# Two-layer mixture-of-experts and ternary feed-forward kernel: order of the last gating, weight loads by matrix, gathers released by a count, ternary units regrouped

### Which function is being tuned?

```python
# x, f: (4, 512, 512), so 2048 tokens of 512 channels
def ffn0(h):                                # 8 experts, top 1, and a shared one
    t = h.reshape(-1, 512)
    logits = t @ router_w
    idx, score = argmax(logits, -1), sigmoid(max(logits, -1))
    ts = t * score[:, None]
    out = 0
    for e in range(8):
        m = (idx == e)[:, None]
        te = where(m, ts, 0)
        out += where(m, (silu(te @ gate_w[e]) * (te @ up_w[e])) @ down_w[e], 0)
    return out + silu(t @ shared_gate_w) * (t @ shared_up_w) @ shared_down_w

def bitlinear(x, w):                        # ternary weights, 8 bit activations
    rms = rsqrt(max(mean(w * w), EPS))
    wq = clip(round(w * rms), -1, 1) / rms
    s = 127 / max(max(abs(x), -1), EPS)
    return (clip(round(x * s), -128, 127) / s) @ wq.T

x = x + ffn0(mix(x, f, f, w0, u0, cond))
x = x + bitlinear(gelu(bitlinear(mix(x, f, f, w1c, u1c, cond), w1)), w2)   # w1 (2048, 512), w2 (512, 2048)
```

### Which lines change?

- The tanh, the gating and the hidden product of the shared part's last step (k = 15) stand one step earlier in the programs of ScalarE and VectorE, ahead of the quotient and of the exponentials of the next chunk.
- Each expert matrix is asked for by itself, once the same matrix of the expert two before has been read by its last tile; the rounds wait for each matrix by itself. SyncE no longer waits for all three before it goes on. Each expert gets one tile at least.
- The gathers wait until the tiles that hold tokens are stored, by a count from the routing table, and no longer for all 23. Their loop holds the gathers only; the products of tiles 2 to 15 follow in a loop of their own. Seven more zero tiles are stored, to `slot_out`.
- Ternary units: two in each of rounds 0 to 7 and four in each of rounds 14 to 17, where there was one in each of rounds 0 to 11 and then two. The loads that add `x` come four per round.
- Before the last copy of the rounds ScalarE calls Gelu once on one column. The first two tiles of the feed-forward are taken in another order.

```diff
     def units_of(s):
-        if s < 12:
-            return [s]
-        if s < 14:
-            return [2 * s - 12, 2 * s - 11]
-        return [u for u in (2 * s - 12, 2 * s - 11) if u < NU]
+        if s < 8:
+            return [2 * s, 2 * s + 1]
+        return list(range(4 * (s - 10), 4 * (s - 9))) if 14 <= s < 18 else []
...
+            one(v_.tensor_scalar(r(1), r(1), 1.0, None, ALU.max))
...
-            st.mark(v_.tensor_scalar(tabi[:, 0, 0:24], tabf[:, 0, 0:24], 48.0, 48.0, ALU.mult, ALU.add))
+            st.mark(v_.tensor_scalar(tabi[:, 0, 0:24], tabf[:, 0, 0:24], 16.0, 16.0, ALU.mult, ALU.add))
...
+            st.mark(v_.tensor_scalar(tabi[:, 3, 0:E], rs[0:1, 2, 0:E], float(NT), None, ALU.add))
+            rc = cmp3[:, 0, 0:3, :].rearrange("p s e -> p (s e)").rearrange("p (a s) -> p a s", a=2)
             st.settle()
+            one(v_.tensor_tensor(out=rc, in0=iota_s[0:1, 0:24].rearrange("p (s a) -> p a s", a=2),
+                                 in1=rs[0:1, 2, E - 1:E].unsqueeze(2).to_broadcast([1, 2, 12]), op=ALU.is_lt))
+            one(v_.tensor_reduce(rs[0:1, 6, 0:2], rc, AX.X, ALU.add))
+            one(v_.tensor_scalar(tabi[:, 2, E:E + 2], rs[0:1, 6, 0:2], 16.0, None, ALU.mult))
...
+                if NCH - 4 <= n < NCH:
+                    for s in range(NT + 2 * (n - NCH + 4), min(NT + 2 * (n - NCH + 4) + 2, NS)):
+                        sp.dma_start(moe_v[s], zero).then_inc(s_zero, 16)
+
+            def matrix(e, m):
+                if e:
+                    sp.wait_ge(s_wl[m], 16 * e)
+                dst = wexp[:, (e % 2) * WE:(e % 2 + 1) * WE].rearrange("p (m k f) -> p m k f", m=3, k=KC)
+                sp.dma_start(dst[:, m], expert_w[e, m]).then_inc(s_wl[m], 16)
...
             for e in range(E):
                 if e == 1:
-                    sp.wait_ge(s_u, NT)
+                    sp.wait_ge(s_g, NT)
                 if e == 2:
                     sp.wait_ge(s_tab, 1)
                 if e >= 2:
-                    tiles = sp.value_load(tabi[0:1, 2, e - 2:e - 1], min_val=1, max_val=NS + 1)
-                    sp.wait_ge(s_eo, tiles)
-                for j in range(3):
-                    if e == 1 and j == 2:
-                        sp.wait_ge(s_down, NT)
-                    sp.dma_start(dst[:, j], expert_w[e, j]).then_inc(s_wl, 16)
-                sp.wait_ge(s_wl, 48 * (e + 1))
+                    sp.wait_ge(s_g, rounds_of(e - 2, 3, NT))
+                matrix(e, 0)
+                if e == 1:
+                    sp.wait_ge(s_u, NT)
+                if e >= 2:
+                    sp.wait_ge(s_u, rounds_of(e - 2, 3, NT))
+                matrix(e, 1)
+                if e == 1:
+                    sp.wait_ge(s_down, NT)
+                if e >= 2:
+                    sp.wait_ge(s_eo, rounds_of(e - 2, 2, 1))
+                matrix(e, 2)
+            for m in range(3):
+                sp.wait_ge(s_wl[m], 16 * E)
+            stored = [sp.value_load(tabi[0:1, 2, E + a:E + a + 1], min_val=16, max_val=16 * 12) for a in range(2)]
+            for a in range(2):
+                sp.wait_ge(s_ost[a], stored[a])
+                sp.sem_inc(s_filled, 1)
...
# gpsimd
                 elif s < NS - 2:
-                    for m in range(2 * (s - 13), min(2 * (s - 12), NT)):
+                    for m in range(4 * (s - 13), min(4 * (s - 12), NT)):
                         add_x(m)
...
             pool.wait_ge(s_resid, 16 * NT)
-            for a in range(2):
-                pool.wait_ge(s_ost[a], 16 * ((NS + 1 - a) // 2))
-            for t in range(NT + 4):
+            pool.wait_ge(s_filled, 2)
+            for t in range(NT + 3):
                 if t < NT:
                     g.indirect_dma_start(resid[:, t * C:(t + 1) * C], None, slot_out[:, :],
...
-                if t >= 4 + 2:
-                    m = t - 4
-                    r = r1tok[:, m * C:(m + 1) * C]
...
+            for m in range(2, NT):
+                r = r1tok[:, m * C:(m + 1) * C]
...
# scalar
-                if FIRST + 5 <= z:
+                if FIRST + 5 <= z < NCH + 3:
                     down_copy(k - 5)
...
-                if 0 <= k < NT:
+                if 0 <= k < NT - 1:
                     gate_tanh(k)
+                if k == NT - 2:
+                    down_copy(k - 4)
+                    gate_tanh(NT - 1)
                 if z == NCH + 3:
                     act.wait_ge(s_scat, 16 * NT)
                     act.wait_ge(s_stat, NU)
                     xe_load(0)
                     xe_load(1)
+                    down_copy(NT - 5)
...
+            a_(sc[:, 0, 15:16], half[:], ACT.Gelu)
             o_copy(NS - 1)
...
             tanh_1(2)
+            q1T_copy(0)
             scaled_1(1)
-            q1T_copy(0)
             tanh_1(3)
...
# tensor: e_gate, e_up and e_down each wait with
+            def e_loaded(s, m):
+                pe.wait_ge(s_wl[m], pe.value_load(tabi[0:1, 0, s:s + 1], min_val=16, max_val=16 * E))
...
-            q1_tr(0)
-            q1_tr(1)
             for t in range(NT + 3):
+                if t < 2:
+                    q1_tr(t)
...
# vector
-                if 0 <= k < NT:
+                if 0 <= k < NT - 1:
                     gate_t(k)
                 if n is not None:
                     invert(n)
-                if 0 <= k < NT:
+                if 0 <= k < NT - 1:
                     hidden(k)
                     if k % 4 == 0:
                         logits(k // 4)
+                if k == NT - 2:
+                    gate_t(NT - 1)
+                    hidden(NT - 1)
                 if n is not None:
                     quotient(n)
...
-                scale_1(t)
-                round_1(t)
+                if t == 0:
+                    scale_1(0)
+            round_1(0)
+            scale_1(1)
+            round_1(1)
```

More of the change, by code:

```diff
@@ L170, in build @@
         score = sb("score", [P, NT])
-        tabi = sb("tabi", [1, 3, 32], I32)
+        tabi = sb("tabi", [1, 4, 32], I32)
         pos = sb("pos", [P, NT], U32)
@@ L246, in build @@
         s_rms = sem("s_rms")
-        s_wl = sem("s_wl")
+        s_wl = [sem("s_wl0"), sem("s_wl1"), sem("s_wl2")]
         s_xe = [sem("s_xe0"), sem("s_xe1")]
@@ L255, in build @@
         s_ost = [sem("s_ost0"), sem("s_ost1")]
+        s_filled = sem("s_filled")
         s_rtr = sem("s_rtr")
@@ L400, in _, with rounds_of @@
                         sp.dma_start(rows_v[s], zero).then_inc(s_zero, 16)
+                if NCH - 4 <= n < NCH:
[6 more added lines that the diff above has]
+                sp.dma_start(dst[:, m], expert_w[e, m]).then_inc(s_wl[m], 16)
+            def rounds_of(e, row, first):
+                return sp.value_load(tabi[0:1, row, e:e + 1], min_val=first + 1, max_val=first + NS)
             for e in range(E):
-                dst = wexp[:, (e % 2) * WE:(e % 2 + 1) * WE].rearrange("p (m k f) -> p m k f", m=3, k=KC)
                 if e == 1:
-                    sp.wait_ge(s_u, NT)
+                    sp.wait_ge(s_g, NT)
                 if e == 2:
@@ L444, in _ @@
                 sp.wait_ge(s_store[a], 16 * NT // 2)
+                sp.wait_ge(s_ost[a], 16 * ((NS + 1 - a) // 2))
         @block.gpsimd
@@ L558, in _ @@
                 if z == NCH + 1:
-                    pool.wait_ge(s_zero, 16 * (NS + 1))
+                    pool.wait_ge(s_zero, 16 * (NS + 1 + E - 1))
                     pool.wait_ge(s_pos, 1)
@@ L590, in _ @@
                                          compute_op=ALU.add).then_inc(s_mo[t % 4], 16)
-                if 3 <= t < NT + 3:
+                if t >= 3:
                     pool.wait_ge(s_mo[(t - 3) % 4], 16 * ((t - 3) // 4 + 1))
                     pool.sem_inc(s_x1, 1)
-                if t >= 4 + 2:
-                    m = t - 4
-                    r = r1tok[:, m * C:(m + 1) * C]
[L599 to L604, removed]
+            for m in range(2, NT):
+                r = r1tok[:, m * C:(m + 1) * C]
+                pool.wait_ge(s_t1, m + 1)
+                if m == 2:
+                    pool.wait_ge(s_y1, 2)
+                st.mark(g.tensor_tensor(out=t1[:, m % 2], in0=t1[:, m % 2], in1=r, op=ALU.mult))
+                st.settle()
+                g.tensor_tensor(out=r, in0=r, in1=t1[:, m % 2], op=ALU.add).then_inc(s_y1, 1)
         @block.scalar
@@ L959, in e_weights @@
                 return pe.value_load(tabi[0:1, 1, s:s + 1], min_val=0, max_val=WE)
+            def e_loaded(s, m):
+                pe.wait_ge(s_wl[m], pe.value_load(tabi[0:1, 0, s:s + 1], min_val=16, max_val=16 * E))
             def e_gate(s):
-                loads = pe.value_load(tabi[0:1, 0, s:s + 1], min_val=48, max_val=48 * E)
                 at = e_weights(s)
-                pe.wait_ge(s_wl, loads)
+                e_loaded(s, 0)
                 pe.wait_ge(s_xeT, s + 1)
@@ L970, in e_up @@
                 at = e_weights(s)
+                e_loaded(s, 1)
                 pe.wait_ge(s_h, NT + s)
@@ L980, in e_down @@
                 at = e_weights(s)
```

(3 more changed lines are left out.)

### Where does the old version spend its time?

One profiled execution on the slowest core, in us unless ns is written; L12 is line 12 of the kernel. 1 busy time (PEld: TensorE's weight loads), 2 busy tenths in 40 slices (PEclk: granted clock), 3 DMA queues, 4 the chain that ended last, 5 costly groups with the idle time before them and its releaser, 6 DMA issues.

```text
span 700.2 us, 6917 instructions
## 1 busy us (share of the span) xinstructions
PE 576.2 (82%) x1838; PEld 269.2 (38%) x1838; DVE 486.1 (69%) x612; ACT 343.1 (49%) x562; POOL 319.9 (46%) x317
## 2 busy tenths in 40 slices
PE   0009929989999949999999999889799808999997
PEld 0004404434444314454545454434344303444442
DVE  4997997999947393999999897011011037999983
ACT  5534635536522313554545463334244328888871
POOL 4773643745534742445454545224133077564200
PEclk9999959999999979999999999999899958999999
DMA  4752442342302455223635377588564075898565
GB/s 154 252 167 81 161 165 89 120 152 92 105 15 100 172 209 215 86 75 118 244 105 209 135 272 259 148 269 244 151 146 105 31 112 98 129 181 148 134 147 135
DMA packets 76837, 103.82 MB, mean 148 GB/s; under 512 B 45440, under 2 KB 45568, under 8 KB 73344
## 3 DMA queue, kind: packets, MB, share of 16 engines
q1 hardware_dynamic: 60624, 66.93, 31.1%
q0 software_dynamic: 9408, 24.12, 14.8%
q10 hardware_dynamic: 6768, 12.32, 5.2%
HBM read 72.43 MB, written 20.71 MB: 133 GB/s over the span
## 4 chain that ended last, share of the span: by engine, by line
PE 49%; issue 15%; DVE 13%; DMA 11%; POOL 8%; ACT 3%; SPq 1%; POOLq 0%; DVEq 0%; ACTq 0%
PE bank L954 19%; PE bank L984 9%; DMA wexp<-in_expert_w_dram 8%; PE bank L1017 7%; PE bank L1026 6%; PE bank L852 3%; PE bank L880 2%; DVE fwd L1057 2%; POOL both L509 2%; DVE fwd L1060 2%; POOL slot_rows L536 2%; POOL both L515 2%; DVE both L1076 2%; DVE region L1095 1%; DVE both L1066 1%
## 5 line engine op out<-in xcount | busy, mean ns | idle before, releaser
L954 PE MATMUL bank<-wexp,work 128*128 x368 | 169.3, 604 | 13.4 <-DMA wexp<-in_expert_w_dram 13.3
L498 POOL TENSOR_TENSOR src<-src,kT 128x512 f32<-128x512 f32 x32 | 41.8, 1305 | 156.2 <-ACT src L623 143.2
L1076 DVE RECIPROCAL both<-both 128x512 f32<-128x512 f32 x32 | 107.1, 3346 | 0.2
L954 PEld LDWEIGHTS bank<-wexp,work 128*128 128x128 f32 x368 | 69.2, 194 | 94.8 <-issue 94.8
L1102 DVE SCALAR_TENSOR_TENSOR work<-work,bank 128x512 f32<-128x512 f32 x39 | 26.7, 684 | 96.7 <-ACT work L641 96.5
L984 PE MATMUL bank<-wexp,work 128*128 x184 | 82.8, 593 | 1.4 <-ACT work L681 1.4
L880 PE MATMUL bank<-wexp,region 128*128 128x512 f32 x128 | 59.8, 613 | 11.2 <-DVE region L1119 9.4
L641 ACT ACTIVATE work<-bank 128x512 f32<-128x512 f32 x39 | 23.3, 596 | 89.0 <-PE bank L954 53.1
L891 PE MATMUL bank<-region,rw 128*32 128x512 f32 x32 | 6.5, 899 | 69.7 <-DVE region L1095 69.7
L1017 PE MATMUL bank<-region,wexp 128*128 128x512 bf16 x256 | 60.3, 389 | 4.2 <-DMA wexp<-wexp 2.6
L919 PE MATMUL bank<-region,wexp 128*128 128x512 f32 x128 | 63.4, 641 | 0.0
(11 more groups left out here) (144 smaller groups left out, 975.6 us busy)
## 6 DMA issues: line engine op xcount, KB each, us to landing
wexp<-in_expert_w_dram SPq DMA_DIRECT2D x24, 1024.0 KB, 8.3
slot_rows<-work SPq DMA_DIRECT2D x24, 256.0 KB, 3.5
work<-slot_rows ACTq DMA_DIRECT2D x23, 256.0 KB, 2.7
slot_out<-work ACTq DMA_DIRECT2D x23, 256.0 KB, 4.5
kT<-in_ft_dram SPq DMA_DIRECT2D x20, 256.0 KB, 2.6
tx<-in_xt_dram SPq DMA_DIRECT2D x16, 256.0 KB, 2.7
work<-in_w1t_dram SPq DMA_DIRECT2D x16, 256.0 KB, 2.8
work<-in_w2t_dram SPq DMA_DIRECT2D x16, 256.0 KB, 3.3
```

The source lines that it names most:

```text
L498: g.tensor_tensor(out=src[:, 1], in0=src[:, 0], in1=kT[:, p], op=ALU.mult).then_inc(s_pre, 1)
L954: last = mm(ps[:, :], xeT[:, s % 2, k, :], wexp[:, bass.ds(at + (m_ * KC + k) * F, F)], start=k == 0, stop=k == KC - 1)
L1076: v_.reciprocal(h_den, h_den).then_inc(s_rec, 1)
```

### How fast was the old version?

| | |
|---|---|
| time, median of 3 runs | 705.72 us (700.89 to 707.06) |
| profiled execution, own time | 701.95 us |
| its span | 700.2 us |
| TensorE busy | 576.2 us (82%) |
| VectorE busy | 486.1 us (69%) |
| ScalarE busy | 343.1 us (49%) |
| GpSimd busy | 319.9 us (46%) |
| chain that ended last | PE 49%, issue 15%, DVE 13%, DMA 11%, POOL 8%, ACT 3% |

### What was expected?

The kernel was taken as a TensorE chain with three interruptions (end of the shared part, expert weights, tail): 705.7 - 11 - 15 - 12 + 1 = 669, and ramp gains after the tail bring it to 667 us, range 654 to 682.

### What happened to the run time?

Faster: a run takes 2.8% less time than it did.

| | before | after |
|---|---|---|
| time, median | 703.65 us (4 runs, 700.89 to 707.06) | 684.34 us (4 runs, 683.27 to 685.17) |
| ratio | | 0.9722, 95% interval 0.9669 to 0.9776 |
| span of the profiled execution | 700.2 us | 683.4 us |

The kernel is 19.3 us faster, 2.7%, about half of what was forecast; the time lies 2.3 us above the range. Medians are over all runs, ratios and intervals over the fast ones alone, so a ratio can differ a little from the quotient of two medians. Four marks of the timelines split the two spans: the first gate product of the rounds; the start of the transposes in round 1, behind the same wait of 0.92 us in both; the start of the last copy of the rounds; the end.

What follows compares the result with a forecast made beforehand.

Steps and rivals of the forecast that it cites:

- the earlier gating: End of the shared part: TensorE's waits for ScalarE's copy and VectorE's last gating go; 13.5 us summed, 11 taken.
- the weights by matrix: Expert rounds: TensorE's 13.3 us idle for weights goes, slowed matmuls add 2 to 4 us; 15 us taken.
- the tail: Last copy to first hidden product, 18.5 us: gathers run under the last rounds, about 6 us remain; 12 us taken.
- its start-up: After the tail: ramp gains bring the forecast from 669 to 667 us.
- the regrouped ternary units: ScalarE in the rounds: work doubled in eight rounds, quadrupled in four; ScalarE half idle, rounds bound by TensorE; 1 us lost.
- the way to a slower kernel: Units wait in ScalarE for loads, GpSimd for units; 23 rounds grow 2 us each, tail gathers held back: 710 us; slower 0.02.
- the late landing of a load of GpSimd: Start of routed work, from about 260 us: gating meets the first expert weights' landing, delaying the load; 11 taken of 13.5 us.

### Why was the prediction half wrong?

**The main cause.** The change was forecast as a sum of parts: 11 us from the earlier gating, 15 from the weights by matrix, 12 from the tail and 2 more in its start-up, 1 lost to the regrouped ternary units (roundings of second-layer weights, done by ScalarE). The step that failed is the 1 us. Four units and four additions of `x` (indirect loads that GpSimd issues) in one round make a loop between GpSimd and ScalarE of 17.1 to 17.6 us, where TensorE needs 11.2 us for a round. ScalarE's copies for the down products stand behind the units in its program, so TensorE waited 0.64, 3.26, 3.95 and 4.49 us in rounds 15 to 18, behind the units of rounds 14 to 17, and two sets of eight matmuls behind took 5.39 and 5.16 us instead of 3.70. Where 1 us was counted, the stretch lost 16.5. With the late units spread over eight rounds, all else as changed, the kernel took 672.4 us instead of 684.3, and the rounds from the first transposes to the last copy 242.9 us instead of 259.4. With the four units kept and only the additions put back to two per round it took 672.5 us: the rounds 247.5 us, so 12.0 of the 16.5 came back, and 5.6 us less in the tail than with the units spread, where the gathers started later. So most of the loss is the two together in one round; four units with two additions still cost about 4.5 us. The forecast also took the four units for four times what stood in these rounds; the kernel before had two there, so it is twice.

**The sum does not add.** In the kernel before, the same regrouping alone changed nothing that can be measured (703.5 against 703.9 us, ratio 1.0018, 0.9977 to 1.0060, which is 1.6 us less to 4.2 more), so the 1 us fits there and not here. In the old kernel TensorE stood idle in the same rounds for weights, and while it waited for the units (11.6 us at two down products) the weights arrived: its waits for them fell from 13.3 to 4.1 us. The two waits overlap and are not paid twice. The stretch of rounds, from one profiled execution of each of four kernels:

| us, transposes of round 1 to last copy | weights three at a time | weights by matrix |
|---|---|---|
| late units two per round | 260.6 | 242.9 |
| units and additions four per round | 265.4 | 259.4 |

(The lower left has units and additions regrouped, the upper right only the late units put back.) In this table the weights by matrix are worth 17.7 us with the units spread and 5.9 beside the grouped ones; the grouping costs 4.7 with the old loads and 16.5 with the new. The squares are not quite alike: the kernel before has its early units as they were and its additions two per round, the upper right has neither. With the early units put back too the upper right is 247.2 us, and the figures are 13.5 and 5.9, and 4.7 and 12.3. The direction is the same, and by whole times the regrouping costs nothing measurable in the old kernel and 7.5 to 11.9 us in the new. I had priced each part against the trace of before, where the other one's slack hid it.

**The weights, forecast 15 us.** The mechanism and the size were right: waits for weights went from 13.3 us to none, and with the late units spread the stretch is 17.7 us shorter (13.5 with the early units put back as well). Of the 17.7, what is not waiting is mostly two sets of eight matmuls behind such waits, which took 5.22 and 5.83 us in the kernel before and 3.60 without a wait. Reading the idle time of TensorE and not the transfers on the chain was right: the chain gives 12.0, 14.1, 13.2 and 15.5 us for four transfers, and most of each ran under a tile's work.

**The ternary units' mistake in detail.** I had read ScalarE as half idle and asked whether four units fit in it by busy time; they do (ScalarE is busy 34.1 of the 72 us from 442 to 514). What counts is the path through two buffers: a unit's load may be issued only when the unit two before is done, by an engine that has four additions of 1.9 us each in its program between, and it was used 6.3 to 6.8 us after its issue. Whether the additions cost more by GpSimd's time or by their transfers was not separated. I named it as the way to a slower kernel, but spread over all 23 rounds and with full slots, and gave it no part of the likely case.

**The early gating, forecast 11 us.** The first gate product of the expert rounds began 13.2 us earlier, where 13.5 were summed; the agreement is partly luck, as executions with the same first stage differ by up to 2.6 us at this mark. Of the 13.2, 5.9 us were lost in the next two rounds, so 7.4 remain. I had allowed 2.5 us for the late landing of a load of GpSimd, 256 KB of `kT` for the second layer's recurrence. It took 5.7 us while the transfers, most of them expert weights, ran at 417 to 425 GB/s (some 5 MB in 12 us), and TensorE waited 3.89 us and then ran at a granted clock of 0.50, the 1.2 GHz level, between 274 and 280 us. With the second expert's weights held back until that load had landed, the stretch took 25.8 us instead of 30.8 and the kernel 680.0 us instead of 684.3. The two come from different queues, GpSimd's and SyncE's; the Trainium skill, "DMA: Bandwidth & Descriptors", section "Issuing engines are not separate DMA queues", says that such transfers run on the same 16 DMA engines and interleave. The trace agrees: the share of the engines in use was 1.01 to 1.02 in that stretch, and the load landed 5.7 us after its issue where the median of GpSimd's loads of `kT` is 3.1 us.

On the clock the Trainium skill, "TensorE: Matmul & The Clock Gate", section "What's actually happening", says that the throttled state is the default and activity releases it. The trace agrees as far as it goes: the granted clock was 1.00 from 256 to 268 us, where TensorE was busy throughout, and 0.50 from 274 to 280 us, behind the wait of 3.89 us.

**The tail, forecast 12 us and 2 of start-up.** It gave 8.2. The gap from the last copy to the first hidden product fell by 11.6 us, as forecast: three tiles held no tokens and the gathers ran under the last rounds. But 2.7 us were given back before the first output product, and 0.7 after it. The 16 gathers take GpSimd 30 us, and the product of tile 2, which the third hidden product needs, stands behind the landing of the last one, 10.1 us after the last copy. I had expected a gain in this start-up. Moving that one product ahead of the last waits, in the kernel with the late units spread, shortened last copy to end from 139.1 to 135.0 us. What the rest of the start-up waits for was not tried.

**The parts together.** By the marks of the profiles the start gave 7.4 us where 11 were forecast, the weights 17.7 where it was 15, the tail 8.2 where it was 14, and the units took 16.5 where it was 1: 16.8 us in all where it was 39. The weights and the units could be split in another way, as the table shows.

**The early units and the range.** Two units in each of rounds 0 to 7 cost nothing that shows: with them put back as well the kernel took 676.8 us, not less than the 672.4 with only the late ones put back. The range of 654 to 682 us left too little room for the case in which two gains and one cost share the same idle time.

### What carries over to other kernels?

Price each part of a change against the kernel that the other parts leave, not against the trace of before: a wait that one part removes may be the slack in which another part's cost was hidden. For work with two buffers, follow the loop of load, use and release through every engine's program, with all that stands between two issues on the engine that issues the loads, and compare its length with the round; busy shares do not show it. When large loads are asked for earlier, look for the small load that will be under way at the same time and that an in-order engine waits for.

### What did the runs show of the hardware?

- In the changed kernel GpSimd's loads of `kT`, 256 KB each, land 3.1 us after their issue in the median, and 5.7 us after it where 417 to 425 GB/s are moved in all. With the stretch behind the issue at 47 GB/s the data is used 3.1 us after the issue.
- An indirect DMA of 128 rows of 2 KB held GpSimd 1.5 to 1.7 us, with 0.3 us between two, so 16 gathers are 30 us in which GpSimd does nothing else.
- In the changed kernel TensorE had three waits of 3.26, 3.95 and 4.49 us: behind the first the eight matmuls took 3.70 us, behind the others 5.39 and 5.16, with a granted clock of 0.60 from 488 to 492 us and 0.50 from 506 to 509. A wait of 1.66 us in another run had 3.70 us behind it, and one of 3.29 us had 6.64. The length of the wait alone does not tell whether the clock has fallen.
- Six profiled executions of kernels with the same first stage began the rounds between 257.27 and 259.88 us. Differences of 2 to 3 us between two kernels are better read from marks within a stage than from the spans.
